# Row scatters split around the roots on GpSimd, and query low halves taken earlier on VectorE, in the attention steps of a cross-attention and mixture-of-experts kernel

### Which function is being tuned?

```python
q = split_heads(Qn @ wq); k = split_heads(Kn @ wk); v = split_heads(Vn @ wv)
attn = einsum('bhqd,bhkd->bhqk', l2norm(q), l2norm(k))
x = Q + einsum('bhqk,bhkd->bhqd', attn, v) @ wo + bo
x = x + gelu(layernorm(x) @ w1 + b1) @ w2 + b2
...
x = x + routed(layernorm(x)) + shared(layernorm(x))
```

### What was edited?

On POOL the eight row scatters of batch b-3 are split into two halves of four. The first half now stands before `x_scales(b + 2)` (the roots for the new rows), the second half after it, still before `attended_scales(b)`. In step 6 there are no new rows, so there both halves follow each other.

On DVE `queries_lo(b + 1, 0)` moves from the head of step b+1 to the end of step b, before `combine_weights` and `rows_stats`. `queries_lo(b, 1)` and `z_norm(b - 2)` move up, ahead of `blocks_low`, `h_low(b - 1, 0)` and `x_statistics`. No operation is added or removed.

```diff
 # DVE
             def step(b):
-                queries_lo(b, 0)
+                if b == 0:
+                    queries_lo(0, 0)
                 if live(b - 3):
                     slot_rows(b - 3)
+                queries_lo(b, 1)
+                if live(b - 2):
+                    z_norm(b - 2)
                 if b > 1:
                     blocks_low(b + 1)
                 if live(b - 1):
                     h_low(b - 1, 0)
-                if live(b - 2):
-                    z_norm(b - 2)
                 if live(b + 2):
                     x_statistics(b + 2)
-                queries_lo(b, 1)
                 if live(b + 2):
                     x_mean_variance(b + 2)
...
                 queries_norm(b + 1, 1)
+                queries_lo(b + 1, 0)
                 if live(b - 2):
                     combine_weights(b - 2)
...
-            queries_lo(7, 0)
             slot_rows(4)
             h_low(6, 0)
             z_norm(5)
 # POOL
             def step(b):
+                if live(b - 3):
+                    scatter(b - 3, (0,))
                 if live(b + 2):
                     x_scales(b + 2)
                 if live(b - 3):
-                    scatter(b - 3)
+                    scatter(b - 3, (1,))
                 attended_scales(b)
```

### What does the profiler show before the change?

One profiled execution on the slowest core, in us unless ns is written; L12 is line 12 of the kernel. 1 busy time (PEld: TensorE's weight loads), 2 busy tenths in 40 slices (PEclk: granted clock), 3 DMA queues, 4 the chain that ended last, 5 costly groups with the idle time before them and its releaser, 6 DMA issues.

```text
span 565.5 us, 10456 instructions
## 1 busy us (share of the span) xinstructions
PE 484.1 (86%) x3400; PEld 440.5 (78%) x3400; DVE 390.9 (69%) x893; ACT 309.1 (55%) x561; POOL 318.9 (56%) x317
## 2 busy tenths in 40 slices
PE   6899988999998798799789888698882999999942
PEld 5477777789997698689689887687872999997832
DVE  4754656777699477786686988677771576753786
ACT  4467455764748337356275557457441687875310
POOL 5487866537354764656665567512777666674000
PEclk9999999999999989899899998879787899999986
DMA  6246059999999800101001543355544666643952
GB/s 214 75 144 228 3 188 306 307 335 335 321 331 339 308 15 21 64 1 54 32 30 56 178 172 107 134 168 172 186 150 148 190 202 201 204 145 123 403 215 79
DMA packets 33913, 97.32 MB, mean 172 GB/s; under 512 B 5213, under 2 KB 22469, under 8 KB 33093
## 3 DMA queue, kind: packets, MB, share of 16 engines
q1 hardware_dynamic: 26389, 76.43, 42.0%
q0 software_dynamic: 6912, 19.93, 9.5%
q10 hardware_dynamic: 560, 0.30, 0.3%
HBM read 74.33 MB, written 60.06 MB: 238 GB/s over the span
## 4 chain that ended last, share of the span: by engine, by line
PE 52%; DVE 20%; POOL 12%; issue 8%; DMA 3%; ACT 2%; SPq 1%; DVEq 0%; POOLq 0%; ACTq 0%
PE bank L499 33%; POOL slots L1914 7%; PE bank L713 7%; PE bank L536 3%; DVE acc L1682 3%; PE bank L556 3%; PE bank L763 2%; DVE qnT_lo L374 2%; POOL choices L1931 2%; DMA slots<-zrow,slot_row 2%; DVE qn L1315 1%; POOL rs_n L1820 1%; DMA kv_z<-in_ctx 1%; PE bank L799 1%; DVE kv_z L1228 1%
## 5 line engine op out<-in xcount | busy, mean ns | idle before, releaser
L1931 POOL DMA_INDIRECT choices<-ybuf,dest_tile x80 | 77.3, 967 | 43.0 <-ACT ybuf L1150 26.8
L1914 POOL DMA_INDIRECT slots<-zrow,slot_row x64 | 73.2, 1144 | 32.9 <-issue 17.6
L1820 POOL TENSOR_TENSOR rs_n<-rs_n,half 128x16 f32<-128x16 f32 (+1 forms) x24 | 71.5, 2981 | 2.0
L499 PE MATMUL bank<-ew,zTr_hi 128*128 x320 | 63.2, 295 | 0.4 <-DVE hp L1658 0.4
L499 PEld LDWEIGHTS bank<-ew,zTr_hi 128*128 128x128 f32 x320 | 52.6, 202 | 0.9 <-issue 0.7
L499 PE MATMUL bank<-ew,zTr_lo 128*128 x160 | 46.8, 292 | 0.0
L713 PE MATMUL bank<-w_hi,h_hi 128*128 128x256 f32 x128 | 38.1, 297 | 2.9 <-DVE h_lo L374 1.6
L763 PE MATMUL bank<-ident,zg 128*128 128x128 f32 x160 | 26.9, 295 | 14.1 <-DMA zg<-slots 14.1
L499 PE MATMUL bank<-W_hi,qnT_hi 128*128 128x256 f32 x128 | 37.3, 292 | 1.5 <-DVE qnT_lo L374 1.5
L499 PE MATMUL bank<-xnT_hi,w_hi 128*128 128x256 f32 x128 | 37.5, 293 | 0.5 <-DVE xnT_lo L374 0.5
L374 DVE TENSOR_TENSOR zTr_lo<-bank,zTr_hi 128x512 fp32r<-128x512 f32 x40 | 27.5, 688 | 15.0 <-ACT zTr_hi L1130 12.9
(11 more groups left out here) (241 smaller groups left out, 1630.8 us busy)
## 6 DMA issues: line engine op xcount, KB each, us to landing
slots<-pad_block SPq DMA_DIRECT2D x16, 2304.0 KB, 23.5
zg<-slots SPq DMA_DIRECT2D x80, 144.0 KB
fin<-choices SPq DMA_DIRECT2D x16, 512.0 KB, 11.1
ew_raw<-in_experts SPq DMA_DIRECT2D x16, 384.0 KB, 4.4
qn<-in_L_xattn_w SPq DMA_DIRECT2D x4, 512.0 KB, 4.7
acc<-in_x SPq DMA_DIRECT2D x4, 512.0 KB, 5.6
out<-acc SPq DMA_DIRECT2D x4, 512.0 KB, 3.3
choices<-ybuf,dest_tile POOLq DMA_INDIRECT x80, 2.6
```

The costliest lines, as they stand in the source:

```text
L499: last = pe.matmul(out_, a, b, start=(n == 0 and m == 0), stop=(n == len(chunks) - 1 and m == 2))
L1820: return pool.tensor_tensor(dst, dst, half[0:dst.shape[0], 0:n], ALU.pow)
L1914: pool.indirect_dma_start(slots, bass.IndirectOffsetOnAxis(slot_row[:, a % 2, TOPK * t + j:TOPK * t + j + 1], 0), zrow[:, a % 2, t, :], No ...
L1931: pool.indirect_dma_start(choices, bass.IndirectOffsetOnAxis(dest_tile[:, k % 8, t:t + 1], 0), ybuf[k % 8][:, t, :], None).then_inc(y_out[ ...
```

### How fast was the old version?

| what | value |
|---|---|
| median of 3 runs | 566.09 us (563.96 to 566.51) |
| the profiled execution's own time | 567.24 us |
| its span | 565.5 us |
| busy PE / DVE / POOL / ACT | 86% / 69% / 56% / 55% |
| chain that ended last | PE 52%, DVE 20%, POOL 12%, issue 8% |
| on the chain, POOL's row scatters (`slots`, L1914) | 7% |
| on the chain, DVE's query low halves (`qnT_lo`, L374) | 2% |

### Did it help?

Faster: a run takes 3.1% less time than it did.

The changed kernel takes 547.77 us (median of 4 runs, 546.66 to 550.05) against 566.3 us for the kernel before (563.96 to 566.65): a ratio of 0.9686, with a 95% interval of 0.9646 to 0.9727, or 18.5 us less. The profiled execution took 547.69 us.

What follows compares the result with a forecast made beforehand. PE's waits were taken to bound the attention steps, with POOL setting the longest in steps 3 to 5. Gains of 10.5, 2.8 and 2.4 us sum to 15.7, so about 550 us, between 542 and 558.

Steps and rivals of the forecast that it cites:

- about 3.5 us each: Attention steps 3, 4 and 5: each gains about 3.5 us as POOL is free sooner, 10.5 us in all.
- a wait of one to two microseconds left at the attended rows: PE at the attended rows: it arrives sooner, and one to two microseconds of wait stay, since POOL sets that moment.
- half of the scatters in the idle stretch would free POOL only 3.5 us sooner: POOL's idle stretch: four scatters take 5.1 us, but row numbers come about a microsecond into it, so 3.5 us.
- The query matmuls behind the long wait: Twelve PE matmuls, 4.34 us in step 5, 2.75 in step 6: 1.6 us more in three steps, half counted, 2.4.
- about 1.4 each: Steps 2 and 6, which POOL does not hold: each gains about 1.4 us, 2.8 us in all.
- simply start sooner: The later stages: no work is added, so they should only start sooner.
- strongest way to a slower kernel: DVE waits for ACT's second query copies, 1.5 us in six steps, scatter half gaining nothing: about 575 us; slower 0.04.

### Why the prediction held, and where its terms were off

The prediction was 550 us, between 542 and 558; 547.77 us was measured.

The main cause is the one it named: POOL (GpSimd) issued eight row scatters late in the step, ahead of work that PE (TensorE) waited for. In steps 3 to 5 POOL sat idle until the new rows' statistics came, then took their roots and issued the scatters, and the root of the attended rows, for which PE waited 3.3 us, stood behind them. With four of the eight scatters moved into the idle stretch, and DVE (VectorE) left as it was, those waits, 10.0 us in three steps, were gone, and the kernel took 554.74 us, 11.7 less than the kernel before beside it (566.48). With DVE's new order alone it took 567.32 us, no gain. With both, PE comes sooner and 1.9 us of the 10.0 are left.

The two parts do not add up, they stand in series. With DVE's order alone PE came sooner to the attended rows and waited 5.4 us there instead of 3.3. Only with POOL out of the way do DVE's query low halves count, and then they are worth the 7 us between 554.74 and 547.77. Part of that is the clock: in the profiled execution with the split alone, PE's clock fell to 0.69 or 0.70 behind the wait for the low halves in steps 4 to 6, and the 24 matmuls there took 4.1 to 4.4 us instead of the 2.87 that such a group takes at 1.00. The prediction did reckon with this order, as it let POOL set the moment in each of the three steps. It did not say that each part hides the other's gain.

Point by point:

- For steps 3, 4 and 5 the prediction took "about 3.5 us each", with a wait of one to two microseconds left at the attended rows. Too small: the lost waits come to 14.5 us for the three steps, 4.8 each (8.1 at the attended rows, 4.6 at the second query transposes, 1.8 at the router's transposes), and only 0.6 to 0.7 us is left at the attended rows. The step that failed is the guess that half of the scatters in the idle stretch would free POOL only 3.5 us sooner, because their row numbers come late. From DVE's addition of the dense layer's rows to the end of the scatters in step 5 it was 24.0 us, and is 19.4: 4.6 less. With the scatters split alone it was 20.2, so 3.8 come from the split, near the guess. The other 0.8 come from DVE's new order, which brings the row numbers sooner and which that term left out: POOL idles 0.44 us ahead of the first scatter, against 1.62 with the split alone.
- The query matmuls behind the long wait were slow, and the prediction counted half of that as gained, 2.4 us. In the profiled executions the whole came back: 2.1, 1.6 and 1.6 us, 5.3 in all. The granted clock behind the wait was 0.52 to 0.67 before and is 1.00 after. With the wait filled by transposes whose results nothing uses, and nothing else changed, the kernel took 562.89 us, 3.6 less, and the clock behind those waits stayed at 1.00; so the term lies between 3.6 and 5.3, above what was counted. The Trainium skill's page "TensorE: Matmul & The Clock Gate" tells in the section "What's actually happening" that the array's clock has two levels, 1.2 and 2.4 GHz, and that idleness brings the lower one; the trace agrees, with 0.52 of full speed, so mostly the lower level, in the 5.9 us behind step 3's wait.
- For steps 2 and 6 the prediction took "about 1.4 each". Step 2 gained 0.1, because the trace of before has no wait there (135 to 165 us): a wait seen in step 5 was carried over to step 2. Step 6's interval is 2.6 us shorter, of which 1.6 is the clock behind step 5's wait, so about 1.0 is its own gain.
- The prediction let the later stages "simply start sooner". From the root in batch 7 to the end it is 229.9 us before and 230.0 after, so they do. But the interval of batch 7 grew by 1.4 us, which was not foreseen, and this is the clock. PE's two waits ahead of the router's transposes (0.9 and 1.3 us) became one of 2.5, the clock behind it fell to 0.55, and the transposes and the twelve matmuls behind them took 3.5 us instead of 2.1. That neither part of the change brings this by its waits alone is shown by two kernels: with DVE's order alone the wait was 2.53 us too, the clock stayed at 1.00 and the interval at 31.64 us; with the scatters split alone the two waits were those of the kernel before (0.89 and 1.34 us), yet the clock fell to 0.56 and the interval was 33.05 us.
- The prediction's strongest way to a slower kernel was DVE held up by ACT's (ScalarE's) second query copies. DVE does stand still there, for 0.58 us in step 5, but at the router's transposes PE then waits only 0.2 us.

Altogether the span is 19.6 us shorter against a forecast of 15.7: 1.3 too much for step 2 and 0.4 for step 6, 4.0 too little for the three steps, 2.9 for the clock, and 1.4 given back. Errors of 6.9 us one way and 3.1 the other partly cancelled, so the number is closer than its terms. The medians moved by 18.5.

### What carries over to other kernels?

When an engine idles early in a step and is late at the end of it, look at what waits for nothing that is still missing, and put that first; with all eight scatters ahead of the roots the kernel was at least as fast (545.26 us), so the order among the rest was free here. Judge two reorderings on two engines together, not one at a time: the second was worth nothing alone and 7 us behind the first. A wait on TensorE may cost more than its length, so read the granted clock of the matmuls behind it: here twelve of them took 4.34 us behind a wait of 3.3, and 2.75 behind one of 0.6.

### What did the runs show of the hardware?

The length of a wait alone did not tell whether the clock would fall. With the scatters split alone, PE waited 1.88 us ahead of the second query transposes in step 3 and the clock behind it stayed at 1.00; in step 4 it waited 1.81 us at the same place and the clock behind it was 0.69. Step 3 comes first; the DMA engines were much busier there (a share of 0.96 against 0.10), and whether that matters is not shown.

```profile
176.50:182.00 5.50, 4.56 (x38) 4.24 (x38) 5.39 (x13) 4.25 (x10) 3.11 (x4) 1.00 0.96 296
209.50:215.00 5.50, 5.47 (x33) 5.38 (x34) 5.39 (x13) 2.94 (x6) 3.27 (x4) 0.69 0.10 40
```

In batch 7 two kernels had the same wait of 2.52 us ahead of the router's transposes: in the changed kernel the clock behind it was 0.55, with all scatters ahead of the roots it was 1.00. The stretch before the transposes and the one behind them, from the changed kernel first, then from the other:

```profile
298.80:302.40 3.60, 1.09 (x10) 0.85 (x9) 3.43 (x15) 3.35 (x7) 1.42 (x3) 0.97 0.01 2
302.40:306.00 3.60, 3.59 (x19) 3.59 (x20) 3.49 (x5) 1.60 (x4) 2.85 (x3) 0.55 0.25 87
```

```profile
297.90:301.40 3.50, 1.05 (x10) 0.81 (x8) 3.33 (x14) 3.29 (x7) 1.35 (x3) 1.00 0.01 2
301.40:305.00 3.60, 3.53 (x30) 3.53 (x31) 3.55 (x6) 2.99 (x6) 2.99 (x3) 1.00 0.24 87
```

PE was busy for about 1.1 us of either stretch before, so what decided it stays open. From root to root batch 7 took 33.05 us in the changed kernel and 31.66 in the other, which is 1.4 of the 3.4 us between their two spans. The single executions point the same way: at a mean granted clock of 0.946 the kernel with all scatters ahead took 547.8 us and the changed kernel 546.66 and 547.84; at 0.956 the former took 544.26 and 544.77. So much of the 2.5 us between their medians may be the clock.
